# Linear-attention and expert layer: the value projection replaced by a feature-token product, x turned on TensorE, tokens and experts gathered in another order

### What does this kernel compute?

```python
xn = _layernorm(x)                      # x: (4, 8192, 1024) fp32
# attention branch
h = layer_norm(xn, norm1_g, norm1_b)
qkv = einsum('bnc,oc->bno', h, qkv_w)   # 16 heads of 64
q = elu(q) + 1.0
k = elu(k) + 1.0
kv = einsum('bhnd,bhne->bhde', k, v)
ksum = sum(k, axis=2)
z = 1.0 / (einsum('bhnd,bhd->bhn', q, ksum) + EPS_ATTN)
attn_out = einsum('bhnd,bhde->bhne', q, kv) * z[..., None]
y = xn + einsum('bnc,oc->bno', attn_out, proj_w) + proj_b
h = layer_norm(y, norm2_g, norm2_b)
s = y + einsum(gelu(einsum(h, fc1_w) + fc1_b), fc2_w) + fc2_b     # 1024 -> 4096 -> 1024
# expert branch, on the same xn
out = shared experts: silu(xn @ wg_s) * (xn @ wu_s) @ wd_s        # 2 of width 512
comb = top 2 of 16 of softmax(xn @ router_w), made to sum to 1
out += sum over experts e: comb_e * (silu(xn @ wg_r[e]) * (xn @ wu_r[e])) @ wd_r[e]   # width 256
x = x + s * silu(out)
```

### Which lines change?

- x is loaded once, by rows. The normalised tile is turned by eight transposes on TensorE, and ScalarE copies it out of PSUM (`turn_tile`, `turn`). The own half is stored turned as `xt_d`, for the queries and the shared experts.
- The value projection and the sum of key features times values are gone. In their place TensorE multiplies normalised tokens with key features, 8 tiles at a time (`cross`); the eight 128x1024 products of each set are added up in SBUF by VectorE for the first three sets, then by ScalarE and GpSimd. After the last tile 64 small products with the value weights turn the sum into kv (`close_kv`). The key sums are added up on GpSimd.
- In the query stage the group of x is scaled ahead of the projection (`scale_x`), in place of the scaling of each product; the features take two VectorE operations and no GpSimd ones, and the division moves to GpSimd.
- A table of token numbers by slot is made with one-hot products; the expert stage gathers token rows by it. The zero fill, the scatter and the bf16 copy of the experts' weights are gone.
- The routed tiles go in four interleaved walks of 20 tiles, with a ring of 4 weight buffers that are gathered from the fp32 weights.
- fc1 is loaded half during the expert stage and half at its end, fc2 after its last routed tile; h2 of the first group is turned before the expert stage ends.

```diff
+def tile_of(j):
+
+    return j % NW * WALK + j // NW
...
+        def load_group(n):
+
+            g = n % NG
+            if n < 2:
+                w.wait_ge("k", NT - 1)
+                for k in range(3):
+                    w.wait_ge("xt_stored", NO - 1 - k)
+            elif n == 2:
+                w.wait_ge("fk", NT - 1)
+            elif n < 11:
+                w.wait_ge("q", 8 * (n - 3) + 7)
...
+        def turn_tile(i):
+            w.wait_ge("xn", i)
+            if i:
+                w.wait_ge("xt", i - 1)
+            src = xn0[i % 3] if i < NO else xr[i % 18]
+            for c in range(8):
+                last = t.transpose(turned[:, c * 128:(c + 1) * 128], chunk_of(src, c, 128), identb.ap())
+            last.then_inc(*count("pe", "turned", i))
+
+        def keys(i):
+            w.wait_ge("xt", i)
+            if i >= 2:
+                w.wait_ge("keys", i - 2)
             for h in range(2):
...
+                for k in range(8):
+                    if i == 0 and h == 0:
+                        w.wait_ge("wk", k)
+                    last = t.matmul(PS[i % 2][:, h * 512:(h + 1) * 512], chunk_of(xts[i % 3], k, 128),
+                                    wk.ap()[:, k * D + h * 512:k * D + h * 512 + 512],
+                                    start=k == 0, stop=k == 7)
+            last.then_inc(*count("pe", "k", i))
...
-        def accumulate(tile):
-            w.wait_ge("fk", tile, 0)
-            w.wait_ge("fk", tile, 1)
-            w.wait_ge("read", "v", tile, 0)
-            w.wait_ge("read", "v", tile, 1)
-            for p in range(8):
-                bank, c0 = kv_at(p)
-                last = t.matmul(bank[:, c0:c0 + 129], fk[tile % 5].ap()[:, p * 128:(p + 1) * 128],
-                                vb[tile % 3].ap()[:, p * 130:p * 130 + 129], start=False,
-                                stop=tile == NT - 1 and p in (2, 5, 7))
...
+        def cross(n):
+
+            c, b = n // 8, n % 8
+            w.wait_ge("fk", 8 * c + 7)
+            w.wait_ge("normed", 8 * c + 7)
+            if n == 0:
+                w.wait_ge("kb1")
+            elif n == 56:
+                w.wait_ge("keys", NT - 2)
+            else:
+                w.wait_ge("cross_read", n - 1 if n < 56 else n - 2)
+            bank = ktx_bank(n)
             for h in range(2):
...
+                for i in range(8):
+                    tile = 8 * c + i
+                    last = t.matmul(bank[:, h * 512:(h + 1) * 512], chunk_of(xr[tile % 18], b, 128),
+                                    fk[tile % 16].ap()[:, h * 512:(h + 1) * 512],
+                                    start=i == 0, stop=i == 7)
+            last.then_inc(*count("pe", "cross", n))
...
+        def close_kv():
+            for b in range(8):
+                w.wait_ge("cross_read", 56 + b)
+            w.wait_ge("wv_loaded")
             for p in range(8):
...
+                for b in range(8):
+                    last = t.matmul(PS[3][:, p * 128:(p + 1) * 128],
+                                    wv.ap()[:, b * D + p * 128:b * D + p * 128 + 128],
+                                    xtk.ap()[:, b * D + p * 128:b * D + p * 128 + 128],
+                                    start=b == 0, stop=b == 7)
+            last.then_inc(*count("pe", "kv"))
...
+        def keys(t):
+            w.wait_ge("k", t)
+            w.wait_ge("kb1")
+            if t < NO:
+                w.wait_ge("ratio", t)
+                scale = rr.ap()[:, t:t + 1]
+            else:
+                scale = c_of(C_ONE)
+            if t >= 2:
+                w.wait_ge("exp_k", t - 2)
+            v.scalar_tensor_tensor(kp[t % 2].ap(), PS[t % 2][:, :], scale, kb1.ap(),
+                                   op0=ALU.mult, op1=ALU.add).then_inc(*count("dve", "keys", t))
...
+                w.wait_ge("ks", t - 16)
+            v.scalar_tensor_tensor(fk[t % 16].ap(), ke[t % 2].ap(), 1.0, kp[t % 2].ap(),
+                                   op0=ALU.min, op1=ALU.max).then_inc(*count("dve", "fk", t))
...
+        def gather_cross(n):
+
+            b = n % 8
+            w.wait_ge("cross", n)
+            dst = chunk_of(accf, b, D)
+            if n < 8:
+                if n == 0:
+                    w.wait_ge("wkr", 7)
+                v.tensor_scalar(dst, ktx_bank(n)[:, :], g1c.ap()[:, b:b + 1], None,
+                                op0=ALU.mult).then_inc(*count("dve", "cross_read", n))
+            elif n < 56:
+                w.wait_ge("cross_read", n - 8)
+                v.scalar_tensor_tensor(dst, ktx_bank(n)[:, :], g1c.ap()[:, b:b + 1], dst,
+                                       op0=ALU.mult, op1=ALU.add).then_inc(*count("dve", "cross_read", n))
+            else:
+                w.wait_ge("added", 48 + b)
+                w.wait_ge("normed", NT - 1)
+                v.scalar_tensor_tensor(chunk_of(xtk, b, D), ktx_bank(n)[:, :], g1c.ap()[:, b:b + 1], dst,
+                                       op0=ALU.mult, op1=ALU.add).then_inc(*count("dve", "cross_read", n))
+            if n < 56:
+                count.same(("added", n), ("cross_read", n))
...
+        def scale_x(g, q):
+
+            w.wait_ge("group", g)
+            w.wait_ge("sbc_done", g)
+            a = xtg[g % 3].ap()[:, q * 1024:(q + 1) * 1024]
+            v.tensor_tensor(_t3(a, 128), _t3(a, 128),
+                            sbc[g % 2].ap()[:, q * 128:(q + 1) * 128].unsqueeze(1).broadcast_to((128, 8, 128)),
+                            op=ALU.mult).then_inc(*count("dve", "xs", g, q))
...
+        def query_features(n):
+            g, c = n // 8, n % 8
+            w.wait_ge("exp_q", n)
+            v.tensor_scalar(qe[n % 3].ap(), qe[n % 3].ap(), 1.0, None, op0=ALU.min).then_inc(*count("dve"))
+            if g >= 3:
+                w.wait_ge("proj", 8 * (g - 3) + 7)
             w.wait_own()
...
-        def scale_q(n):
-            g = n // 8
-            w.wait_ge("q", n)
-            w.wait_ge("sbc_done", g)
-            if n >= 3:
-                w.wait_ge("fq", n - 3)
-            v.tensor_tensor(us[n % 3].ap(), pb[n % 3][:, :], sbc[g % 2].ap(), op=ALU.mult).then_inc(
-                *count("dve", "u", n))
...
+        def norm(t):
+            w.wait_ge("offsets", t)
+            if t < NO:
+                if t >= 3:
+                    w.wait_ge("turned", t - 3)
+                    w.wait_ge("xn_stored", t - 3)
+                s.activation(xn0[t % 3].ap(), xb[t % 4].ap(), AF.Identity, scale=ring2(ss, t, 0),
+                             bias=ring2(nm, t, 0)).then_inc(*count("act", "xn", t))
+            if t >= 18:
+                w.wait_ge("cross", tail_of(t, 18))
+                if t - 18 >= NO:
+                    w.wait_ge("turned", t - 18)
+            s.activation(xr[t % 18].ap(), xb[t % 4].ap(), AF.Identity, scale=ring2(ss, t, 1),
+                         bias=ring2(nm, t, 1)).then_inc(*count("act", "normed", t))
+            if t >= NO:
+                count.same(("xn", t), ("normed", t))
+
+        def turn(t):
+            w.wait_ge("turned", t)
             if t >= 3:
...
+                w.wait_ge("k", t - 3)
+                if t - 3 < NO:
+                    w.wait_ge("logit", t - 3)
+                    w.wait_ge("xt_stored", t - 3)
+            s.activation(xts[t % 3].ap(), turned[:, 0:1024], AF.Copy).then_inc(*count("act", "xt", t))
+
...
+        def move_cross(n):
+            w.wait_ge("cross", n)
+            if n > 24:
+                w.wait_ge("added", n - 1)
+            s.activation(ktmp.ap(), ktx_bank(n)[:, :], AF.Copy,
+                         scale=g1c.ap()[:, n % 8:n % 8 + 1]).then_inc(*count("act", "cross_read", n))
...
-        def load_xt(n):
-
-            if 2 <= n <= 17:
-                w.wait_ge("group", n - 2)
-            elif n > 17:
-                w.wait_ge("q", 8 * (n - 18) + 7)
-            t0 = (n % 16) * 512
-            g.dma_start(out=_t3(xt[n % 2].ap(), 512),
-                        in_=xT.rearrange("(a p) t -> p a t", p=128)[:, :, t0:t0 + 512]).then_inc(
-                *count(f"xt_load{n % 2}", "xt", n, by=16))
...
+        def sum_keys(t):
+            w.wait_ge("fk", t)
+            if t == 0:
+                g.tensor_copy(ksacc.ap(), fk[0].ap()).then_inc(*count("pool", "ks", 0))
+            else:
+                w.wait_own()
+                g.tensor_tensor(ksacc.ap(), ksacc.ap(), fk[t % 16].ap(), op=ALU.add).then_inc(
+                    *count("pool", "ks", t))
+
+        def add_cross(n):
+            w.wait_ge("cross_read", n)
+            w.wait_ge("added", n - 8)
+            a = chunk_of(accf, n % 8, D)
+            g.tensor_tensor(a, a, ktmp.ap(), op=ALU.add).then_inc(*count("pool", "added", n))
...
+        def divide(n):
+            gr, c = n // 8, n % 8
+            w.wait_ge("z", n)
+            a = chunk_of(fq[gr % 3], c)
+            g.tensor_tensor(a, a, zz[n % 2].ap(), op=ALU.mult).then_inc(*count("pool", "fqz", n))
+
+        def gather_tokens(j):
+            t = tile_of(j)
+            if j >= 4:
```

(148 more changed lines are left out.)

1395 lines of the change are left out of this document (597 added, 798 removed).

### Where does the old version spend its time?

How to read it: one execution, slowest core, us unless ns; L and a number is a source line. 1 busy time by engine, 2 the same in 40 slices (tenths; PEclk the granted TensorE clock), 3 DMA queues, 4 the chain that set the end, 5 groups by cost and what they waited for, 6 DMA issues and landing times.

```text
span 2714.1 us, 33177 instructions; the slowest of 8 cores (2631.3 to 2714.1 us)
## 1 busy us (share of the span) xinstructions
PE 2273.5 (84%) x11254; PEld 1064.2 (39%) x11479; DVE 1064.7 (39%) x1745; ACT 830.3 (31%) x1329; POOL 622.7 (23%) x477
## 2 busy tenths in 40 slices
PE   2965766775687998888899989929999999999998
PEld 1432323332342443334344444414444444444443
DVE  2643435562687888322223222201331413414224
ACT  1321222332235767322233323302213122131230
POOL 2000000032589987011111111110210201202111
PEclk8988878987799999889999999969999999999999
DMA  8589999999942765587887776581232322313222
GB/s 183 133 187 172 165 174 185 137 164 180 197 134 38 141 139 127 169 236 195 223 256 244 214 206 230 142 167 42 99 100 62 118 63 78 124 47 109 79 77 78
DMA packets 223525, 394.73 MB, mean 145 GB/s; under 512 B 85248, under 2 KB 138624, under 8 KB 215424
## 3 DMA queue, kind: packets, MB, share of 16 engines
q0 software_dynamic: 58320, 186.94, 34.9%
q1 hardware_dynamic: 165040, 205.66, 24.7%
HBM read 393.84 MB, written 133.69 MB: 194 GB/s over the span
## 4 chain that ended last, share of the span: by engine, by line
PE 60%; DMA 19%; DVE 6%; issue 4%; SPq 4%; ACT 2%; another core or an unknown queue 2%; POOL 2%; DVEq 0%; POOLq 0%; ACTq 0%
PE pb L883 16%; PE pb L901 16%; DMA xb<-x 10%; PE pb L564 8%; PE pb L781 6%; PE pb L830 4%; DMA xg<-xg_d 3%; PE pb L795 3%; DMA wrb<-wr_d,widx 3%; PE pb L849 2%; DMA h2t<-h_d 2%; SPq L414 1%; PE pb L818 1%; POOL us L1747 1%
## 5 line engine op out<-in xcount | busy, mean ns | idle before, releaser
L883 PE MATMUL pb<-h2t,fc 128*128 128x512 bf16 x2008 | 443.5, 380 | 53.1 <-DVE h2t L1381 50.8
L901 PE MATMUL pb<-fc,ge 128*128 128x512 bf16 x2006 | 441.0, 379 | 2.2
L883 PEld LDWEIGHTS pb<-h2t,fc 128*128 128x128 bf16 x2048 | 201.0, 98 | 294.5 <-issue 54.5
L564 PE MATMUL pb<-wk,xt 128*128 128x512 bf16 x993 | 240.0, 392 | 74.7 <-DMA xt<-xT 58.4
L901 PEld LDWEIGHTS pb<-fc,ge 128*128 128x128 bf16 x2048 | 200.4, 98 | 241.6
L1651 ACT ACTIVATE ge<-pb,f1c 128x512 bf16<-128x512 f32 x256 | 175.9, 687 | 295.2 <-PE pb L883 295.2
L564 PE MATMUL pb<-wv,xt 128*128 128x512 bf16 x999 | 244.3, 396 | 5.3 <-DVE wv L946 3.6
L1785 POOL DMA_INDIRECT wrb<-wr_d,widx x79 | 78.8, 998 | 586.4 <-PE pb L818 506.7
L1401 DVE SCALAR_TENSOR_TENSOR th<-th,acc 128x1024 f32<-128x1024 f32 x32 | 39.1, 1223 | 413.7 <-ACT th L1662 413.7
L1831 POOL TENSOR_TENSOR tt<-tt,y1d 128x1024 f32<-128x1024 f32 x32 | 67.9, 2123 | 556.6 <-DVE tt L1407 556.6
L564 PEld LDWEIGHTS pb<-wk,xt 128*128 128x128 bf16 x1024 | 100.0, 100 | 197.1 <-issue 91.7
(11 more groups left out here) (179 smaller groups left out, 2867.0 us busy)
## 6 DMA issues: line engine op xcount, KB each, us to landing
xb<-x SPq DMA_DIRECT2D x64, 512.0 KB
xt<-xT POOLq DMA_DIRECT2D x24, 1024.0 KB
wr_d<-wr POOLq DMA_DIRECT2D x16, 1536.0 KB
xg<-xg_d SPq DMA_DIRECT2D x79, 256.0 KB
yr_d<-yr SPq DMA_DIRECT2D x79, 256.0 KB
xg_d<-zero SPq DMA_DIRECT2D x14, 1280.0 KB, 16.9
xo<-x SPq DMA_DIRECT2D x32, 512.0 KB
out<-xo SPq DMA_DIRECT2D x32, 512.0 KB, 2.6
```

The lines of the kernel that those rows point to most:

```text
L564: last = t.matmul(bank[:, :], xt[g % 2].ap()[:, k * 512 + q * 128:k * 512 + q * 128 + 128], weights.ap()[:, k * D + h * 512:k * D + h * 51 ...
L883: last = t.matmul(pb[m % 4][:, :], fc1.ap()[:, c * HID + o * 128:c * HID + o * 128 + 128], h2t.ap()[:, c * 512:(c + 1) * 512], start=c == ...
L901: last = t.matmul(pb[4 + 2 * (i % 2) + h][:, :], ge.ap()[:, k * 512 + q * 128:k * 512 + q * 128 + 128], fc2.ap()[:, k * D + h * 512:k * D ...
```

### How fast was the old version?

| | |
|---|---|
| three runs | 2716.69, 2939.57, 3009.54 us |
| profiled execution | 2715.78 us |
| its span on the slowest core (core 0) | 2714.1 us |
| spans of the eight cores | 2631.3 to 2714.1 us |
| mean granted TensorE clock of the cores | 0.931 to 0.941 |
| PE busy | 2273.5 us, 84% of the span |
| DVE, ACT, POOL busy | 1064.7, 830.3, 622.7 us |
| DMA moved | 394.73 MB, mean 145 GB/s |

### What did the forecast say?

Four stages in a row, each bound differently; the key stage was to turn from DMA-bound to TensorE-bound. Key 580, query 280, expert 635, gap 50 and last 894 sum to about 2440 us, range 2350 to 2570.

### Did it help?

The edit saved 9.4% of the run time.

The changed kernel took 2477.45 us in the median of its ten runs, beside 2726.86 us in the median of ten for the kernel before. Four of the changed kernel's ten runs, with one die at a granted clock of 0.81 to 0.90, and three of the other ten were in a slower state of the chip, and the ratio is taken without them: 0.9065, with a 95% interval of 0.9038 to 0.9092, so 9.35% faster. The forecast was 2440 us, with a range of 2350 to 2570.

The account below looks back on a forecast made before the run.

Parts of the forecast that it names:

- the query stage: Queries: loses GpSimd's two operations; 17 TensorE matmuls a unit (3.7 us), VectorE about as much; 280 us with fill, 50 less.
- the expert stage: Routed experts: TensorE work kept, fp32 gathers twice the bytes but fewer times, four walks changing experts together; 635 us.
- the key stage: Keys and values: second read of x, copy, fill and scatter go, so TensorE binds; 580 us, 210 less.
- the gap: Between the stages 50 us stay: h2 is early, but half of fc1 and all of fc2 come late.
- the last stage: Final stage, with fc1 and fc2: stays at 894 us.
- The cause of the gain: Key stage: DMA engines 89% busy; with second read, copy, fill and scatter gone, it should become bound by TensorE.
- The step: Key stage: 45 us of start, 500 us of tiles, 35 us for last products and closing of kv; 580 us.
- The rival: Key tiles take 12 us (270 more), weight gathers cost experts 100; ends near 2800 us; little chance, 0.03 for slower.
- the chain over two PSUM buffers: Key tile's chain over TensorE, ScalarE, VectorE with two or one PSUM buffers: 12 us instead of 7.8, 270 us more.
- clustered gathers of weights: Expert stage, part of the rival: clustered 3 MB weight gathers cost it 100 us.

### Why was the prediction right, and where its parts were wrong?

The total was near: 2440 us was forecast and 2477 measured, inside the range. It was near partly by luck, because terms were missed in opposite directions: the key stage came 21 us shorter than forecast, the expert stage with the gap behind it 34 shorter, the query stage 83 longer and the last stage 3 longer.

**The cause of the gain.** It was said that the key stage, bound by DMA traffic (the DMA engines 88% busy, TensorE busy 539 of 807 us), would become bound by TensorE. That holds. The key stage went from 807 to 559 us. TensorE was then busy for 500 of them, at the full clock. In the kernel before, cutting seven eighths of the second read of x (from the third group on) took it to 697 us, leaving out the copy of the experts' weights took it to 620, and both together took it to 595, with the value projection and the old products still in it. So the main cause of the gain is traffic that is no longer there: cutting it alone gives 212 of the 248 us on the slowest core, and 194 of 227 in the mean of the eight. The two cuts by themselves gave 110 and 188 us, together 212 and not 298; at 595 us TensorE was busy for 520 of them, so little was left to gain from less traffic. All of the rest, the product of features and tokens in place of the value projection among it, comes to 36 us in sum, and its parts were not told apart. The new arithmetic does about the same number of wide products, and the new order needs x only once because TensorE turns it. The step was sized at 580 us: 45 of start, 500 for 64 tiles at 7.8 us, 35 for the last products. Measured are 31 us of start, 480 us from the first tile's transposes to the last one's (7.6 us per tile, and 7.55 between 200 and 270 us of the trace, where TensorE ran without a pause), and 48 us behind them. The closing products with the value weights, which the forecast counted here, ran 3.7 us, and they lie in the query stage as it is cut here.

**The copy could go only because the expert stage changed too.** The forecast took 635 us for the expert stage and kept 50 us behind it. Measured were 651 and nothing, 34 us better in all; that the gap would stay was a missed term. In the kernel before, the transposing load of h2 was issued at 1772 us, behind all of the stage, and held SyncE for 40 us, while TensorE stood still for 51; in the changed kernel it was issued at 1456 us, some 117 us before the stage's end, and took 6. That the early turning removed the gap is read from these traces, and no run isolated it.

The forecast also said that the experts' weights are read in fp32, twice as large, but fewer times. Without the changes of the expert stage the gain is lost: with the copy left out of the kernel before, and its order of tiles and ring of three buffers kept, the expert stage took 1000 us, and the kernel was about 100 us slower than before in spite of the 188 us won in the key stage. The queues tell the traffic (q0 is the software queue, which carries what GpSimd issues; bytes as written, share of the 16 DMA engines' time in the stage), first of the kernel before, then of that run, then of the changed kernel:

```profile
q0 software_dynamic: 16768, 91.25, 46.3%
q1 hardware_dynamic: 61705, 58.95, 28.2%
```

```profile
q0 software_dynamic: 16768, 91.25, 54.0%
q1 hardware_dynamic: 61842, 59.25, 28.5%
```

```profile
q0 software_dynamic: 18240, 53.26, 41.7%
q1 hardware_dynamic: 27707, 36.15, 16.3%
```

The software queue writes the same 91 MB in the first two, but from the bf16 copy they take 46.3% of 718 us, which is 332 us of the engines' time, and from the fp32 weights 54.0% of 1000, which is 540. In the changed kernel it writes 53 MB, 41.7% of 651 us or 271 us, although the token gathers are on it too. So fewer reads more than pay for their double size. They are not the only thing that differs between the last two. In the run without the copy, 102 of the 252 us for which TensorE waited for token rows came right behind two transposing loads of x that held SyncE for 47 and 60 us, the row loads behind them in its order; the changed kernel turns x on TensorE in the key stage and has no such loads. No run separates the two. The Trainium skill, "DMA: Bandwidth & Descriptors", section "SWDGE vs HWDGE vs iDMA", says that a transfer that casts must be issued from GpSimd; here the copy, the turned x of the kernel before and the fp32 gathers are all issued from GpSimd.

**The query stage was the missed term.** It was said to lose GpSimd's two operations (2.1 us in one of them) and so to go from 330 to 280 us. The 330 was itself too large, as the window held the ends of both neighbours: it was 292 us. Measured was 363 us, 71 longer than before. The forecast put 3.7 us of TensorE's work to each of the 64 units (8 groups of tokens by 8 chunks of features), VectorE at about as much, and took this sum with its fill as the length. The sums were right (VectorE was busy for 252 us, 3.9 a unit, against 231 before). The step that failed is the one from them to the length: no engine's sum was the limit, the waits between the engines were. TensorE was busy for only 282 of the 363 us. This is the end of a group, core 1 (start us, us, engine, line, operation):

```profile
710.70 2.35 DVE L1181 TENSOR_TENSOR xtg<-xtg,sbc 128x1024 bf16<-128x1024 bf16 x2
712.97 0.28 DVE L1256 TENSOR_SCALAR qe<-qe 128x512 bf16<-128x512 bf16 x1
713.36 0.75 DVE L1260 SCALAR_TENSOR_TENSOR fq<-ps,bqc,qe 128x512 bf16<-128x512 f32 x1
714.02 4.77 DVE L1181 TENSOR_TENSOR xtg<-xtg,sbc 128x1024 bf16<-128x1024 bf16 x2
715.58 4.24 POOL L1687 TENSOR_TENSOR fq<-fq,zz 128x512 bf16<-128x512 bf16 x2
...
718.94 3.57 PE L661 MATMUL ps<-xtg,wq 128*128 128x512 bf16 x8 [5.46 <-DVE xtg L1181]
722.31 2.63 PE L713 MATMUL ps<-P,fq 128*128 128x512 bf16 x8
724.78 0.38 PE L675 MATMUL ps<-fq,kb 128*128 128x512 bf16 x1
724.99 1.89 PE L661 MATMUL ps<-xtg,wq 128*128 128x512 bf16 x8
```

The four scalings of x of the next group stand in VectorE's order just before the first query product that needs them. TensorE stops for 5.5 us, and its next eight products take 3.57 us instead of 1.89. Seven such stops come to 45 us. Over the stage the granted clock fell from 0.96 to 0.88. Cutting the scaling to an eighth shortened the stage by 31 us. Moving all of it earlier and spreading it took the stops from 45 to 3 us but shortened the stage by only 13, as TensorE then waited longer at other places: 31.5 us instead of 12 for ScalarE to read the denominators. So taking the work away gave more than moving it. Leaving out the reload of x, for which GpSimd waits 57 us, shortened the stage by 6, and by 11 once the scaling was thin. With both cuts the stage took 316 us on core 7, where the changed kernel took 361 and the kernel before 292: 45 of 69 us belong to scaling and reload together, and 24 stay with what no run isolated. Two differences there are candidates. The PSUM buffer of a query product is now held until ScalarE and two VectorE operations are done, where before one VectorE operation freed it. And the denominators have one PSUM buffer instead of two: TensorE waits for ScalarE before their product 21.7 us with both cuts, and 3.6 in the kernel before.

**The rival.** It was said that the chain over two PSUM buffers might stretch a key tile to 12 us. It did not, at 7.6 us. It was also said that clustered gathers of weights might cost the expert stage 100 us. No wait of TensorE in that stage ends with a gather of weights, and the stage took 651 us. Waits between engines appeared in the query stage instead, where the forecast had counted work only.

### What carries over to other kernels?

A stage bound by its transfers is priced by what else must be carried: list every transfer of the stage, and ask which of them serves a later stage. Dropping the copy alone was a loss; it paid only together with the changes of the expert stage, which reads the weights less often. Where two engines are each 70% to 80% busy and work in program order, the sum of their work is no forecast; follow the chain from one unit to the next and count the PSUM buffers in it. And a stop that shows in the trace is not worth its own length: with 42 us of stops gone, the stage was 13 us shorter.

### What did the runs show of the hardware?

- VectorE's bf16 operations stretch beside GpSimd. The scaling of 128x1024 took 1.17 us each while GpSimd was idle (2.35 us for two) and 2.4 us each beside an addition and two products of GpSimd (4.77 us for two); the clip of 128x512 takes 0.28 us at best and 0.79 us in the mean of this stage. GpSimd's own product of 128x512 took 1.16 us alone and 2.1 us each then (4.24 us for two). The Trainium skill, "SBUF — State Buffer", section "SBUF: two separate sides", describes a pair of ports shared by the two engines that one of them holds for a whole instruction while the other is blocked; these rows agree with it.
- After a stop of 5.5 us, eight products of 512 columns took 3.57 us and the next eight 2.63, against 1.89 at full clock. The granted clock was 0.50 during the first eight, which is the lower level of 1.2 GHz, 0.71 during the next and 1.00 after them. So such a stop costs about 2.4 us beyond its own length there.
- The same copy (24 MB as written) cost a stage 35 us where the DMA engines were 44% busy, and 188 us where they were 88% busy.
- With fp32 gathers of weights in the old order, TensorE waited up to 61 us, 252 us in all, for plain loads of 256 KB, and 66 us for the weights themselves. A plain load took up to 32 us from issue to landing. The longest wait came from its place in SyncE's order, behind a transposing load that held SyncE for 60 us, where the same kind of load held it for 4 to 12.5 us beside the gathers from the bf16 copy. The loss shows under another tensor than the one that causes it.
